# Starting the first attention with two pieces of columns and one token group, the rest loaded and split during it

### Which function is being tuned?

```python
x = x + xattn0(layernorm(x), ctx)   # 16 heads of 8, projections Wq, Wk, Wv, Wo with biases
x = x + ffn0(layernorm(x))          # causal latent attention with rotary positions, then top-1 of 4 experts, relu
x = x + xattn1(layernorm(x), ctx)   # 8 heads of 64
x = x + moe1(layernorm(x))          # top-2 of 8 experts, gelu, weighted
```

### Which lines change?

Before the first attention only its five weight blocks, the first 1024 context columns, the constants and token group 0 are waited for. Token groups 1 to 3 and the first four of the 12 other pieces are issued in the same block, but nothing there waits for them. The other tokens come in three transfers of four groups, issued between the stacked operands; the other pieces come one by one as stage buffers in `YW` become free. GpSimd makes both hi and lo of the 12 pieces, three pieces in each of the first four groups. New waits guard the uses: VectorE before a group's statistics, TensorE before the k projection.

```diff
--- before.py
+++ after.py
@@ -48,6 +48,9 @@
     _n += _w
 CH = 1024
 NSPLIT = -(-_n // CH) * CH
+FIRST_COLS = [(OFF["a_q"], 5 * D), (0, CH)]
+NEXT_COLS = [(k, min(CH, end - k)) for begin, end in ((CH, OFF["a_q"]), (OFF["m_q"], NSPLIT)) for k in range(begin, end, CH)]
+CTX_COLS = -(-(OFF["a_q"] - CH) // CH)
 NLATE = 2 * E1 * FF
 SMALL = ["bq", "bk", "bv", "n1", "n2", "lg", "lb", "b1"]
 CONSTANTS = ["ident", "ident16", "pickM", "pickS", "maskM", "maskS", "sel", "row0", "cos", "sin", "mhalf", "euler", "zero",
@@ -126,42 +129,52 @@
     return pe.matmul(out, ll, rh, start=False, stop=last, **kw)
 
 
-def load_and_split(nc, c, src, pairs):
-
-
-    n, STAGES = NSPLIT // CH, 4
+def load_and_split(nc, c, src, X, x, pairs):
+
+
+
     hi, lo = c["parts"].hi, c["parts"].lo
     with ExitStack() as ctx:
-        stage = ctx.enter_context(nc.sbuf_tensor("stage", [P, STAGES, CH], F32))
-        loaded = [ctx.enter_context(nc.semaphore(f"loaded{k}")) for k in range(STAGES)]
+        stage = ctx.enter_context(nc.sbuf_tensor("stage", [P, len(FIRST_COLS), CH], F32))
+        loaded = [ctx.enter_context(nc.semaphore(f"loaded{k}")) for k in range(len(FIRST_COLS))]
         hi_done, lo_done = ctx.enter_context(nc.semaphore("hi_done")), ctx.enter_context(nc.semaphore("lo_done"))
         whole, zeroed = ctx.enter_context(nc.semaphore("whole")), ctx.enter_context(nc.semaphore("operands_zeroed"))
         block = ctx.enter_context(nc.Block())
 
         @block.sync
         def _(sp):
-            for k in range(n):
-                wait(sp, lo_done, k - STAGES + 1)
-                sp.dma_start(stage[:, k % STAGES, :], src[:, k * CH:(k + 1) * CH]).then_inc(loaded[k % STAGES], 16)
+            def tokens(g):
+                n = slice(g * GB, (g + 1) * GB)
+                sp.dma_start(X[:, n], x.rearrange("n t d -> t n d")[:, n]).then_inc(c["x_in"][g], 16)
+
+            tokens(0)
+            for k, (first, width) in enumerate(FIRST_COLS):
+                sp.dma_start(stage[:, k, :width], src[:, first:first + width]).then_inc(loaded[k], 16)
             for dst, source in pairs:
                 sp.dma_start(dst, source).then_inc(whole, 16)
+            tokens(1)
+            for k in range(4):
+                first, width = NEXT_COLS[k]
+                sp.dma_start(c["stage"][:, k, :width], src[:, first:first + width]).then_inc(c["next_loaded"][k], 16)
+            tokens(2)
+            tokens(3)
             sp.wait_ge(whole, 16 * len(pairs))
 
         @block.scalar
         def _(act):
-            for k in range(n):
-                act.wait_ge(loaded[k % STAGES], 16 * (k // STAGES + 1))
-                act.activation(hi[:, k * CH:(k + 1) * CH], stage[:, k % STAGES, :], ACT.Copy).then_inc(hi_done, 1)
+            for k, (first, width) in enumerate(FIRST_COLS):
+                act.wait_ge(loaded[k], 16)
+                act.activation(hi[:, first:first + width], stage[:, k, :width], ACT.Copy).then_inc(hi_done, 1)
 
         @block.vector
         def _(dve):
             dve.memset(c["Ks"][:].bitcast(F32), 0.0).then_inc(zeroed, 1)
             dve.memset(c["ng"][:].bitcast(F32), 0.0).then_inc(zeroed, 1)
-            for k in range(n):
+            dve.memset(c["V"][:], 1.0).then_inc(zeroed, 1)
+            for k, (first, width) in enumerate(FIRST_COLS):
                 dve.wait_ge(hi_done, k + 1)
-                dve.tensor_tensor(lo[:, k * CH:(k + 1) * CH], stage[:, k % STAGES, :], hi[:, k * CH:(k + 1) * CH],
+                dve.tensor_tensor(lo[:, first:first + width], stage[:, k, :width], hi[:, first:first + width],
                                   ALU.subtract).then_inc(lo_done, 1)
-            dve.memset(c["V"][:], 1.0).then_inc(zeroed, 1)
             dve.wait_ge(zeroed, 4)
 
         @block.gpsimd
@@ -325,6 +338,23 @@
                 else:
                     engine.dma_start(Ks[r:P:4, p, :, :GB * NK], (kh, kl, kh)[r][:, :GB * NK]).then_inc(sent, 16)
 
+        def context_here(pe, g):
+
+            if g[0] is not None or g[1] > 4:
+                pe.wait_ge(c["next_lo"], CTX_COLS)
+            elif g[1] > 2:
+                pe.wait_ge(c["next_lo"], 1)
+
+        def tokens_here(dve, g):
+
+            if g[0] is None and g[1] < 4:
+                dve.wait_ge(c["x_in"][g[1]], 16)
+            elif g[0] is None and g[1] < 6:
+                dve.wait_ge(c["x_in"][4], 16)
+            else:
+                for k in range(4, 7):
+                    dve.wait_ge(c["x_in"][k], 16)
+
         @block.tensor
         def _(pe):
             pe.wait_ge(zeroed, 3)
@@ -340,6 +370,7 @@
                     wait(pe, evac, use(g, "x") + 1)
                     mm = product(pe, pP[:, :TG], W.of(f"{tag}_{what}", 0, D), (xh[:], xl[:]))
                 elif what in ("k", "ks") and not latent:
+                    context_here(pe, g)
                     mm = product(pe, pP[:, :GB * KC], W.of("a_k", 0, D), W.of("ctx", lin(g, GB * KC), GB * KC))
                 elif what in ("k", "ks"):
                     pe.wait_ge(lat_lo, lin(g, 1, 1))
@@ -587,6 +618,9 @@
         @block.vector
         def _(dve):
             def norm_stats(g):
+                if not latent:
+                    tokens_here(dve, g)
+                    settle(dve, c)
                 for b in range(GB):
                     dve.bn_stats(stats[:, b, :], X[:, bass.ds(lin(g, GB, b), 1), :]).then_inc(ln_st, 1)
                 for b in range(GB):
@@ -853,24 +887,53 @@
                 rows((None, 0))
                 rows((None, 1))
 
+                def split_next(k):
+                    first, width = NEXT_COLS[k]
+                    piece, cols = c["stage"][:, k % 4, :width], slice(first, first + width)
+                    pool.wait_ge(c["next_loaded"][k % 4], 16 * (k // 4 + 1))
+                    pool.tensor_tensor(W.hi[:, cols], piece, c["zero"][:].to_broadcast([P, width]),
+                                       ALU.add).then_inc(c["next_hi"], 1)
+                    pool.wait_ge(c["next_hi"], k + 1)
+                    pool.tensor_tensor(W.lo[:, cols], piece, W.hi[:, cols], ALU.subtract).then_inc(c["next_lo"], 1)
+
                 def ahead(g, p, nxt, nxt2):
                     if nxt2:
                         rows(shift(g, 2))
+                    if g[0] is None and g[1] < 4:
+                        for k in range(3 * g[1], min(3 * g[1] + 3, len(NEXT_COLS))):
+                            split_next(k)
 
                 groups(pool, ahead)
+                pool.wait_ge(c["next_lo"], len(NEXT_COLS))
 
         @block.sync
         def _(sp):
             sp.wait_ge(zeroed, 3)
 
+            def tokens(q):
+                n = slice(4 * q * GB, 4 * (q + 1) * GB)
+                sp.dma_start(X[:, n], c["ins"]["x"].rearrange("n t d -> t n d")[:, n]).then_inc(c["x_in"][3 + q], 16)
+
+            def load_next(k):
+                first, width = NEXT_COLS[k]
+                sp.wait_ge(c["next_lo"], k - 3)
+                sp.dma_start(c["stage"][:, k % 4, :width],
+                             c["ins"]["split"][:, first:first + width]).then_inc(c["next_loaded"][k % 4], 16)
+
             def begin():
                 stack(sp, (None, 0), 0, "q")
                 stack(sp, (None, 0), 0, "k")
+                if not latent:
+                    tokens(1)
 
             def step(g, p, b, nxt, nxt2):
                 if b == 0 and nxt:
                     stack(sp, shift(g, 1), 1 - p, "q")
                     stack(sp, shift(g, 1), 1 - p, "k")
+                    if not latent and g[0] is None and g[1] < 2:
+                        tokens(g[1] + 2)
+                if b and not latent and g[0] is None and g[1] < 3 and 3 * g[1] + b + 3 < len(NEXT_COLS):
+                    load_next(3 * g[1] + b + 3)
 
             walk(sp, begin, step, lambda: None)
 
@@ -2660,8 +2723,11 @@
         operand("Ks", [P, 2, HQ, TG], F16)
         operand("V", [P, 2, GB, H, HD + 1], F32)
         operand("ng", [P, 2, 8, 8], F16)
-        load_and_split(nc, c, ins["split"], [(X[:], ins["x"].rearrange("n t d -> t n d")), (small[:], ins["small"])]
-                       + [(c[k][:], ins[k]) for k in CONSTANTS])
+        c["stage"] = YW[:, :4 * CH].rearrange("p (k n) -> p k n", k=4)
+        c["x_in"] = [ctx.enter_context(nc.semaphore(f"x_in{k}")) for k in range(7)]
+        c["next_loaded"] = [ctx.enter_context(nc.semaphore(f"next_loaded{k}")) for k in range(4)]
+        c["next_hi"], c["next_lo"] = ctx.enter_context(nc.semaphore("next_hi")), ctx.enter_context(nc.semaphore("next_lo"))
+        load_and_split(nc, c, ins["split"], X, ins["x"], [(small[:], ins["small"])] + [(c[k][:], ins[k]) for k in CONSTANTS])
         with nc.cleanup_on_exit():
             narrow_attention(nc, c, X, Y, False)
         narrow_attention(nc, c, X, Y, True)
```

### What does the profiler show before the change?

How to read it: one execution, slowest core, us unless ns; L and a number is a source line. 1 busy time by engine, 2 the same in 40 slices (tenths; PEclk the granted TensorE clock), 3 DMA queues, 4 the chain that set the end, 5 groups by cost and what they waited for, 6 DMA issues and landing times. The chain is left out here.

```text
span 2033.5 us, 63335 instructions
## 1 busy us (share of the span) xinstructions
PE 1498.9 (74%) x22193; PEld 1116.4 (55%) x22194; DVE 1351.3 (66%) x3721; ACT 1174.1 (58%) x2974; POOL 786.8 (39%) x835
## 2 busy tenths in 40 slices
PE   0688888847887878788423994888888884499991
PEld 0466666624555555565323782666666663377780
DVE  4577777647777777686553663778788775366665
ACT  2366666623544444454432992998888882377770
POOL 0000000013322323231485562447766666466661
PEclk9999999968999999899656996999999896699995
DMA  7010010000101000000012221001110010332227
GB/s 233 30 36 28 29 33 25 26 7 27 33 18 33 23 28 25 27 30 20 20 42 72 74 68 48 22 23 44 45 40 29 29 36 32 83 81 76 81 76 251
DMA packets 110889, 100.81 MB, mean 50 GB/s; under 512 B 17827, under 2 KB 98598, under 8 KB 110656
## 3 DMA queue, kind: packets, MB, share of 16 engines
q1 hardware_dynamic: 87648, 67.02, 11.2%
q0 software_dynamic: 12928, 25.60, 3.9%
q10 hardware_dynamic: 10080, 5.01, 0.8%
HBM read 43.25 MB, written 32.96 MB: 37 GB/s over the span
## 5 line engine op out<-in xcount | busy, mean ns | idle before, releaser
L2545 POOL DMA_INDIRECT e_back<-e_out_rows,e_G x142 | 148.0, 1042 | 99.1 <-issue 59.8
L1489 ACT ACTIVATE w_weights<-w_pS,w_ng 128x77 f32<-128x77 f32 x512 | 158.0, 340 | 25.0 <-DVE w_ng L1588 24.8
L672 DVE TENSOR_REDUCE m_mx<-m_pM 128x8 f32<-128x1024 f32 x128 | 155.5, 1215 | 24.5 <-PE m_pM L380 24.5
L534 ACT ACTIVATE m_PT<-m_pS 128x1024 f32<-128x1024 f32 x128 | 130.5, 1019 | 58.5 <-PE m_pS L409 57.2
L1132 POOL DMA_INDIRECT e_rows<-re_R,re_index x128 | 126.1, 985 | 63.7 <-issue 35.3
L534 ACT ACTIVATE a_PT<-a_pS 77x1024 f32<-77x1024 f32 x128 | 130.6, 1020 | 17.8 <-PE a_pS L409 12.6
L2568 DVE TENSOR_TENSOR e_gl<-e_g,e_gh 128x512 f16<-128x512 f32 x142 | 98.3, 692 | 57.4 <-ACT e_g L2512 53.6
L784 POOL TENSOR_SCALAR a_var<-a_aggr 128x4 f32<-128x4 f32 x16 | 3.1, 193 | 337.5 <-DVE a_aggr L598 337.5
L672 DVE TENSOR_REDUCE a_mx<-a_pM 128x8 f32<-128x616 f32 x128 | 101.4, 792 | 33.2 <-PE a_pM L380 33.1
L1709 POOL TENSOR_TENSOR w_weights<-w_weights,w_rec 128x616 f32<-128x616 f32 x64 | 77.9, 1217 | 106.3 <-DVE w_rec L1592 106.0
L1489 ACT ACTIVATION_READ_ACCUMULATOR w_weights<-w_pS,w_ng 128x1 f32 x512 | 113.5, 222 | 0.0
(11 more groups left out here) (384 smaller groups left out, 5681.1 us busy)
## 6 DMA issues: line engine op xcount, KB each, us to landing
e_G<-e_rows SPq DMA_DIRECT2D x106, 132.0 KB, 2.3
e_B<-e_back SPq DMA_DIRECT2D x16, 512.0 KB, 6.9
stage<-in_split SPq DMA_DIRECT2D x13, 512.0 KB, 5.1
Qs<-a_qh SPq DMA_DIRECT2D x128, 32.0 KB
Qs<-m_qh SPq DMA_DIRECT2D x128, 32.0 KB
Ks<-m_kh SPq DMA_DIRECT2D x32, 128.0 KB
YW<-e_back SPq DMA_DIRECT2D x16, 256.0 KB, 3.2
w_stage<-in_late SPq DMA_DIRECT2D x16, 256.0 KB
```

Of the source, the lines that this page charges most:

```text
L534: act.activation(PT[:NK, b % 2, 8 * half:8 * half + 8, :], pS[:NK, :, :], ACT.Exp, scale=float(1.0 / np.sqrt(HD))).then_inc(exp_done, 1)
L672: dve.tensor_reduce(out=mx[:, 8 * half:8 * half + 8], in_=pM[:, :, :NK], op=ALU.max, axis=AX.X).then_inc(m_max, 1)
L1489: ac = act.activation(weights[:, b % 2, n, :], pS[:, n // HB, n % HB, :KC], ACT.Exp, bias=ng[:, b % 2, n:n + 1], scale=float(WD) ** -0.5, ...
L2545: pool.indirect_dma_start(out=back, out_offset=bass.IndirectOffsetOnAxis(ap=G[:, r, s, D:D + 1].bitcast(I32), axis=0), in_=out_rows[:, r, ...
```

### How fast was the old version?

| what | before |
|---|---|
| time, median of 3 runs | 2028.47 us (2028.07 to 2033.03) |
| the profiled execution | 2035.28 us, span 2033.5 us |
| busy share of the span: TensorE, VectorE, ScalarE, GpSimd | 74%, 66%, 58%, 39% |
| 0 to 20 us: busy TensorE, VectorE, ScalarE, GpSimd; GB/s | 0.00, 12.66, 11.23, 3.70; 275 |
| 20 to 40 us: the same | 0.00, 6.12, 3.80, 0.00; 286 |
| 40 to 60 us: the same | 4.97, 5.49, 1.80, 1.23; 36 |
| 100 to 120 us: the same | 17.45, 15.27, 12.81, 0.85; 33 |
| 200 to 250 us: the same | 43.21, 37.78, 30.87, 2.40; 26 |

### What happened to the run time?

Slower: a run takes 0.61% more time than it did.

The changed kernel is slower: median 2041.77 us against 2029.67 us of the kernel before in the comparison of both, ratio 1.0061 with a 95% interval of [1.0048, 1.0074], that is 12.4 us (9.7 to 15.0). The profiled execution took 2047.65 us, with a span of 2045.8 us.

The account below looks back on a forecast made before the run. No engine was taken to bound the stretch before the first attention; the sync queue's issues made the wait. 2028.5 us less 31 for the start plus 3 for waits and shared traffic gave 2000.5, range 1993 to 2010.

Parts of the forecast that it names:

- The start: Before the first attention: it begins at 13 us, up to 17 if the queue holds again, instead of 45.3; gain 31 us.
- GpSimd's own time: First attention's splitting groups: 4.4 us a piece, 13.2 us for three, fitting GpSimd's 20.5 us wait a group.
- the term for shared traffic: An allowance of 1.5 us added to the forecast time for traffic shared while GpSimd splits during the first attention.
- The prediction's own way to the other side: Four splitting groups: mutual slowing makes three pieces take 26 us, over the group's 21.7; gives back 32 us, 2030; slower 0.02.
- The waits of VectorE: VectorE's new waits in fourteen groups of the first attention, reckoned to add 1.5 us.

### Why was the prediction wrong?

The prediction was 2000.5 us, from 1993 to 2010, and faster with a chance of 0.95; the change made the kernel 12.4 us slower (9.7 to 15.0). The main cause: long instructions given to GpSimd held up VectorE's instructions from SBUF to SBUF, TensorE ran dry behind them, and 41.3 us were lost where 31.8 had been won.

**The start: right.** The prediction counted the issues of the sync queue and put the first attention at 13 us or a little later, a gain of 31 us. It began at 13.58 us instead of 45.34, a gain of 31.8. The gain is real and reaches the end: with the tokens alone deferred and all splitting still ahead of the attention, the attention began 13.9 us earlier and the kernel was 13.6 us faster (9.4 to 17.7).

**GpSimd's own time: right, and the wrong question.** The prediction reckoned 4.4 us a piece and 13.2 us for three, within the 20.5 us that GpSimd waits in a group. A piece took 4.1 us, three took 12.2, and GpSimd still waited 17.4 to 20.1 us behind them. It never came late. But that GpSimd has room says only what the work costs GpSimd.

**What failed: the term for shared traffic.** The prediction added 1.5 us for it. The four groups in which GpSimd splits took 127 us instead of 86, and these 41 us are the main cause of the outcome. They come from GpSimd's instructions holding VectorE, and not from the transfers: the kernel before with nothing but nearly the same work of GpSimd added on an unused buffer (52.9 us of it in the four groups instead of 50.3) was 46.6 us slower (35.6 to 57.5) and lost 39.9 us in its four groups, while the kernel with all token transfers moved, but no splitting by GpSimd, lost 0.5 us in them, at 80 GB/s in the first two. Transfers of columns as well cost little: with GpSimd's work begun later in each group, one group took 22.4 us at 148 GB/s, against 21.3 in the kernel before.

**How a hold works.** VectorE's normalisation of a row block (128x128 float32, SBUF to SBUF) takes 0.34 us. While GpSimd goes through its instructions of 1.89 and 2.13 us, each normalisation ends only when the running one of GpSimd has ended, and one gets through for each of GpSimd's: four took 7.02 us. The negated maximum, 16 columns from SBUF to SBUF, took 1.40 us instead of 0.17. Maxima that read PSUM kept their 0.79 us. With GpSimd's instructions cut to 0.61 and 0.67 us the four took 2.42 us, and the kernel was 11.6 us faster than before (6.7 to 16.5). With the splitting begun only behind the normalisations they took 1.10 us, and the kernel was 19.1 us faster than before (12.2 to 26.2): one added wait turns the sign of the change. The Trainium skill, page "SBUF — State Buffer", section "Who interferes with whom", says that VectorE and GpSimd share a pair of SBUF ports, that `tensor_scalar` among others can run in a mode that uses this pair too, and that whoever issues first then keeps the pair for the whole instruction while the other is fully blocked; it also says that an operation with at most one SBUF input outside those modes does not contend. The trace agrees with both in what was held and what was not: the 7.02 us and 1.40 us of `tensor_scalar`, the unchanged 0.79 us of the maxima. In which mode an instruction ran, it does not show.

**Why 26 us of holds became 41.** In the four groups the normalisations were held for 5.9, 5.3, 6.0 and 5.2 us over their 1.1, and the negated maxima for 1.2 three times and 0.4: 26.5 us. TensorE waited for the negated maximum at the end of that chain, 5.6 to 7.2 us at a time with nothing to do. In such a stretch its granted clock fell from 1.00 to 0.50, which is 1.2 GHz of 2.4, and it stood there for part of the next 20 us. Its busy time for the same matmuls rose from 75.9 to 94.8 us over the four groups. The other 15 us go with that. The four kernels in which GpSimd has this work show it side by side, each against the kernel before, in us over the four groups:

| kernel | VectorE busy | TensorE busy | four groups |
|---|---|---|---|
| changed | +26.6 | +19.0 | +41.3 |
| GpSimd's work alone, added to the kernel before | +29.6 | +13.9 | +39.9 |
| changed, GpSimd's instructions a quarter as long | +6.9 | +14.9 | +20.0 |
| changed, GpSimd's work begun behind the normalisations | +7.7 | +6.4 | +12.4 |

With the short instructions, then, the holds were nearly gone and 13 of the 20.0 us still lost go with the clock. There and with the work begun later, three of the eight groups kept the clock at 1.00, and these lost 1.2 to 1.7 us, about as much as VectorE was busy longer (1.1 to 1.9). Four groups at 0.75 or 0.76 lost 5.8 to 6.3 us, of which VectorE's longer busy time explains 1.7 to 2.8. So the lower clock costs some 4 us a group. This is read from traces; no run kept the holds and took away the lower clock. What makes the clock fall is also open: behind GpSimd's work begun later it fell in the third group, after a negated maximum of 1.24 us and a wait of TensorE of 1.04 us, and not in the first group, after 1.24 and 1.03 us. The Trainium skill, page "TensorE: Matmul & The Clock Gate", section "What's actually happening", describes just two rates, half and full, chosen by how busy the array has been lately. The traces agree on the two rates, 0.50 and 1.00. On the choice they show that much work did not always bring the clock back soon: in one stretch of 10 us of the changed kernel TensorE was busy for 9.65 us and stayed at 0.50 throughout.

**The prediction's own way to the other side.** It named GpSimd and VectorE slowing each other, and priced it at 32 us, 2030 us in all, so the place and nearly the size were there; the 2030 leaves out its own 1.5 us for the new waits. It gave it next to no chance, and it let it begin only where three pieces overran the group at 26 us. The holds needed no overrun. A row in the trace of the kernel before could have said so: in the second attention GpSimd has instructions of 1.14 to 1.27 us beside the same VectorE line. That line in the kernel before, minimum, median and maximum in ns, first and second attention:

```profile
L607 DVE TENSOR_SCALAR a_xn<-X,a_aggr,a_rstd x64: 333/340/346, 48.8 to 366.4; 128x128 f32 x40, 128x128 f32<-128x128 f32 x24
L607 DVE TENSOR_SCALAR YW<-X,m_aggr,m_rstd x64: 333/340/1167, 431.3 to 904.7; - x40, 128x128 f32<-128x128 f32 x24
```

and one such meeting there, where four take 1.94 us instead of 1.1:

```profile
451.58 1.14 POOL L823 TENSOR_TENSOR m_ll<-m_xn,m_lh 64x512 f16<-64x512 f32 x1
451.64 1.94 DVE L607 TENSOR_SCALAR YW<-X,m_aggr,m_rstd 128x128 f32<-128x128 f32 x4 [1.45 <-POOL m_rstd L786]
```

With GpSimd all but idle no normalisation takes over 346 ns; beside its longer instructions the worst takes 1167. The median hides it, the maximum shows it.

**The waits of VectorE: about right.** 1.5 us were reckoned and some 2 us found, in nine groups of 22.3 instead of 22.1 us; that it is these waits is inferred, as all four kernels that have them show it and the kernel before with GpSimd's work added does not.

**What stays open.** The stretch from the last root of the first attention to the start of the second took 66.5 us in the profile of the kernel before and 78.3 in the one of the changed kernel, at a clock of 0.96 and 0.72. That is no effect of the change that can be shown: with the change and GpSimd's instructions a quarter as long it took 66.1 us, and 78.4 both in the kernel before with GpSimd's work added, where no transfer was moved, and in the one with only the tokens deferred, where GpSimd had no such work. What makes the clock fall there in one execution and not in another was not settled; in the profile of the changed kernel all that follows was 10.9 us shorter and made nearly all of it good, and why is open too.

### What carries over to other kernels?

Work given to an idle engine can cost more by what it does to its neighbours than by what it takes: before moving a long elementwise job to GpSimd, list VectorE's SBUF-to-SBUF instructions in that stretch and ask who waits behind them. If it must run there, place it after those instructions or cut it into short ones: here the first turned 12.4 us lost into 19.1 won, the second into 11.6 won. In a trace, look at the maximum duration of an instruction and not only at its median, for that is where such holds show before they become many.

### What did the runs show that was not expected?

A hold hits by the length of GpSimd's instruction and not by the size of what is held: an instruction on 16 columns that takes 0.17 us alone took up to 1.40 in the changed kernel, and up to 1.80 with GpSimd's work begun behind the normalisations. In the changed kernel one held VectorE instruction came through for each of GpSimd's, which stand less than 0.1 us apart, so that the loss is about the number of held instructions times the length of one of GpSimd's (4 normalisations, 7.02 us, at 1.89 to 2.13 us each). And holds of 6.6 us in a group, on average, cost some 10 us, as TensorE's clock went down in the idle stretch and stayed down into the next 20 us; with holds of only 1.7 us a group the clock fell as well in three groups of four.
